# Attention outputs of 12 batches reordered by DMA through device memory instead of by PE transposes, in a decoder layer on 8 cores

## The chip, the cores and the metric

The kernel runs on one Trainium2 chip, on 8 cores. The 128 batches are split evenly: each core computes 16 of them and never talks to another core. The metric is the device time in microseconds of the slowest core, from the first to the last instruction with what lies around them. Each core has TensorE (PE; its weight loads are listed as PEld), VectorE (DVE), ScalarE (ACT), GpSimd (POOL), SyncE (SP), which here only issues DMAs, and 16 DMA engines that all queues share.

## What is computed

For each batch of 128 tokens with 256 features:

```python
x = _layernorm(x + _L0_attn_ref(x, w_qkv, b_qkv, w_out, b_out))
x = _layernorm(x + _L0_xattn_ref(x, ctx, ctx, W_proj, b_proj))
x = _layernorm(x + _L0_ffn_ref(x, gate_w, Wu, Wv, Wo))
# _L0_attn_ref:  q, k, v of x; 16 heads of 16; scores kept where j >= i; softmax; out @ w_out + b_out
# _L0_xattn_ref: q = x, k = v = ctx; 16 heads of 16; scores kept where |i - j| <= 64; y @ W_proj.T + b_proj
# _L0_ffn_ref:   8 experts of width 64, the two with the largest gate logits, silu(u) * v
```

Everything is float32 at the interface.

## The kernel before

One core works on 16 batches `k`. Attention 1 (`i = 0` in the code, self-attention) and attention 2 (`i = 1`, on ctx) go through the same helpers. Buffer names carry the number, so `normed1` is attention 1 and `normed2` is attention 2.

**One attention of one batch.** `scores_of` makes four units of four heads in `bank_s0/1`, `fine_mask` adds the mask, and DVE's `maximum` takes the row maxima from the bank. POOL splits them (`split_maxima`), PE transposes them (`max_transpose`), ACT copies them out, and SP sends them with a small DMA into the stacks (`stack_maxima`). `scores_T` then makes the transposed scores in `bank_t`, ACT takes the exponential into `probs`, POOL masks them, and `weigh` multiplies by the values into `bank_o`, in which each head has a strip of 32 rows: 16 numerators, one denominator, the rest unused. ACT copies the bank to `o_sb` (`sums_out`, L878). PE transposes it in four pieces back into `bank_o` (`tokens`, L678), so that tokens are on the partitions. DVE takes the reciprocal of the 16 denominators of a token (L962) and multiplies (L965), in `normalise`. PE transposes the result in two pieces into `bank_x` (`att_transpose`, L685), ACT copies it to `attT` (`att_out`, L884), and `project` (L697) multiplies by the output weights. Then come the residual, the statistics and the layer norm on DVE with the inverse deviation on POOL.

**The stacks.** q, k, ctx and x1 are each split into three bf16 parts, and the parts are copied by DMA into `stack_q`, `stack_k`, `stack_ctx` and `stack_x` (L449, L506). All of these are issued by SP except those of `stack_k`, which ACT's queue issues.

**The order of work.** Nothing is scheduled at run time. For each engine a table (`SYNC_PLAN`, `TENSOR_PLAN`, `SCALAR_PLAN`, `VECTOR_PLAN`, `GPSIMD_PLAN`) gives every step a turn per batch; `timetable` sorts the steps by turn, and the engine executes them in that order. An engine that has to wait at a step holds up everything behind it. Several batches are in flight at once: `val` and `x1` have four slots, the stacks two to four, `o_sb`, `bank_o` and `attT` of each attention one.

**Warming.** Some turns of PE are two matmuls of zeros into `bank_o` (`warm`, L567), 18 turns in all.

Of the kernel before, what the change touches and what calls it, by code (L numbers as in the profile page):

```python
# [5 lines left out]
ALU = mybir.AluOpType  # L6
# [44 lines left out]
    ("load_ctxT",): (0, 53, 143, 544, 835, 1021, 1238, 1553),  # L51
    ("load_marks",): (1,),
    ("load_xT",): (2, 9, 47, 131, 283, 380, 674, 1159),
    ("load_qkv_weights",): (3,),
    ("load_constants", 3): (10,),
    ("stack_q", 0): (26, 96, 189, 301, 506, 865, 1110, 1400),
    ("stack_q", 1): (35, 107, 208, 317, 523, 874, 1166, 1412),
    ("stack_q", 2): (38, 115, 214, 370, 532, 882, 1173, 1497),
    ("load_constants", 0): (42,),
    ("stack_ctx", 0): (49, 118, 583, 760, 1038, 1303, 1612, 1895),  # L60
    ("stack_ctx", 1): (55, 134, 598, 781, 1050, 1315, 1632, 1910),
    ("stack_ctx", 2): (58, 147, 609, 830, 1059, 1327, 1650, 1929),
    ("load_constants", 1): (63,),
    ("stack_max1",): (90, 139, 206, 246, 378, 466, 569, 686, 859, 1015, 1154, 1278, 1452, 1582, 1723, 1891),
    ("load_x",): (93, 152, 289, 615, 776, 1162, 1283, 1627),
    ("load_ctx",): (156, 230, 470, 665, 1064, 1230, 1343, 1765),
    ("load_constants", 2): (219,),
# [1209 lines left out]
```

## Time and profile before

| | us |
|---|---|
| median of 3 runs (351.38 to 354.4) | 353.16 |
| the profiled execution, its own time | 354.41 |
| its span on the slowest core (core 0) | 352.6 |
| spans of the other cores | 344.4 to 350.4 |
| mean granted TensorE clock, core 0 | 0.964 |

```profile
PE 329.4 (93%) x3752; PEld 262.3 (74%) x3752; DVE 266.5 (76%) x621; ACT 191.0 (54%) x457; POOL 240.7 (68%) x456
```

The line gives busy microseconds, share of the span and number of instructions of each engine. Ends of matmuls are modelled, so the share of PE is higher than the share in which it could not have taken more work.

### The profile page before, as it was taken

The page shows a single profiled execution, that of the slowest core. Times are in us where ns is not written, and L with a number is a line of the kernel's source. Part 1 is how long each engine was busy: PE and PEld are TensorE (multiplying, and loading weights), DVE is VectorE, ACT ScalarE, POOL GpSimd, SP SyncE. Part 2 cuts the span into 40 slices and gives each one's busy share as a digit, 9 for nine tenths or more (in the row PEclk, how much of TensorE's full clock was granted, in tenths as well). Part 3 has the DMA queues.
Part 4 walks back from the last instruction along what each step waited for, and adds up shares of the span by engine and source line. Part 5 has one row for each costly group of instructions (what it writes and reads, how often), then busy time and mean ns, then how long its engine had stood idle before and what let it go on. Part 6 is the DMA issues. An engine that isn't in the chain of part 4 may idle for free.

```text
span 352.6 us, 10600 instructions; the slowest of 8 cores (344.4 to 352.6 us)
## 1 busy us (share of the span) xinstructions
PE 329.4 (93%) x3752; PEld 262.3 (74%) x3752; DVE 266.5 (76%) x621; ACT 191.0 (54%) x457; POOL 240.7 (68%) x456
## 2 busy tenths in 40 slices
PE   8758889799989999999999999999999999999993
PEld 3545767588767788788788888888887878778772
DVE  4965865588768877799786888877788777895674
ACT  2412562766835865655655756455565667446320
POOL 4431985788866997588786878778668776758321
PEclk9985969899999999999999999999999999999999
DMA  5897867564495307532547355042421231101001
GB/s 150 236 233 170 201 176 203 132 177 113 106 212 149 98 4 189 157 93 47 144 132 191 98 165 137 19 127 59 126 76 43 60 94 47 45 5 47 2 15 45
DMA packets 48541, 39.89 MB, mean 113 GB/s; under 512 B 6889, under 2 KB 45929, under 8 KB 48489
## 3 DMA queue, kind: packets, MB, share of 16 engines
q1 hardware_dynamic: 41577, 32.92, 36.3%
q10 hardware_dynamic: 6912, 6.29, 7.1%
q8 instruction: 30, 0.49, 0.6%
q14 instruction: 22, 0.18, 0.2%
HBM read 11.67 MB, written 2.10 MB: 39 GB/s over the span
## 4 chain that ended last, share of the span: by engine, by line
PE 67%; DMA 7%; issue 7%; POOL 6%; SPq 5%; DVE 4%; ACT 3%; ACTq 1%; POOLq 0%; DVEq 0%
PE bank_l L734 10%; PE bank_s L623 8%; PE bank_t L655 7%; PE bank_o L669 6%; PE bank_l L753 6%; PE bank_s L697 4%; PE bank_l L589 4%; PE bank_s L634 4%; PE bank_o L678 4%; PE bank_l L697 3%; DMA stack_q<-part_q 2%; DMA stack_k<-part_k 2%; PE bank_x L685 2%; PE bank_l L602 2%; SPq L449 2%
## 5 line engine op out<-in xcount | busy, mean ns | idle before, releaser
L953 DVE TENSOR_REDUCE negmax<-bank_s 128x4 f32<-128x512 f32 x128 | 85.5, 683 | 23.6 <-PE bank_s L634 21.0
L871 ACT ACTIVATE probs<-bank_t 128x512 f32<-128x512 f32 x128 | 74.8, 597 | 30.6 <-PE bank_o L669 14.8
L1139 POOL TENSOR_SCALAR_AFFINE_SELECT probs<-probs 128x512 f32<-128x512 f32 x64 | 41.9, 664 | 8.1 <-ACT probs L871 7.6
L669 PE MATMUL bank_o<-probs,val 128*32 128x128 f32 x1024 | 40.9, 277 | 0.9 <-POOL probs L1139 0.9
L1144 POOL TENSOR_SCALAR_AFFINE_SELECT probs<-probs 128x256 f32<-128x256 f32 x64 | 28.8, 450 | 17.3 <-ACT probs L871 17.2
L1160 POOL TENSOR_SCALAR vareps<-meanvar 128x1 f32<-128x1 f32 x48 | 12.1, 253 | 34.6 <-DVE meanvar L993 33.9
L623 PE MATMUL bank_s<-stack_k,stack_q 99*128 99x128 bf16 x256 | 26.3, 237 | 7.3 <-DMA stack_k<-part_k 6.5
L753 PE MATMUL bank_l<-wo_sb,hid 128*128 128x256 f32 x128 | 31.2, 386 | 0.7 <-ACT hid L919 0.7
L589 PE MATMUL bank_l<-xT_hl,wqkv_hl 128*128 128x256 f32 x192 | 30.8, 303 | 1.1 <-POOL xT_hl L1183 0.6
L1163 POOL TENSOR_TENSOR rstd<-vareps,mhalf 128x1 f32<-128x1 f32 x48 | 28.2, 587 | 4.0
L669 PEld LDWEIGHTS bank_o<-probs,val 128*32 128x32 f32 x1024 | 25.0, 110 | 5.2 <-issue 2.0
L1146 POOL TENSOR_SCALAR_AFFINE_SELECT probs<-probs 128x256 f32<-128x256 f32 x64 | 28.6, 447 | 0.0
L589 PEld LDWEIGHTS bank_l<-xT_hl,wqkv_hl 128*128 128x128 f32 x192 | 26.0, 201 | 3.5 <-issue 1.9
L623 PEld LDWEIGHTS bank_s<-stack_k,stack_q 99*128 99x128 bf16 x256 | 17.8, 106 | 12.5 <-issue 10.9
L734 PE MATMUL bank_l<-wu_hl,x2T_hl 128*128 128x512 f32 x96 | 26.3, 409 | 0.2 <-DVE z L985 0.2
L753 PEld LDWEIGHTS bank_l<-wo_sb,hid 128*128 128x128 f32 x128 | 23.1, 190 | 4.4 <-ACT hid L919 1.1
L734 PE MATMUL bank_l<-wv_hl,x2T_hl 128*128 128x512 f32 x96 | 26.2, 408 | 0.0
L634 PE MATMUL bank_s<-mask_sb,ident_b 128*32 128x128 bf16 x512 | 26.2, 230 | 0.0
L655 PE MATMUL bank_t<-stack_q,stack_k 101*128 101x128 bf16 x256 | 24.7, 228 | 0.0
L655 PE MATMUL bank_t<-stack_x,stack_ctx 101*128 101x128 bf16 x256 | 23.1, 220 | 1.0 <-DMA stack_x<-negmax_T 1.0
L623 PE MATMUL bank_s<-stack_ctx,stack_x 99*128 99x128 bf16 x256 | 23.3, 219 | 0.5 <-DMA stack_x<-part_x 0.5
L1008 DVE TENSOR_SCALAR x<-z,meanvar,rstd 128x256 f32<-128x256 f32 x32 | 18.6, 584 | 4.6 <-POOL rstd L1163 4.3
(102 smaller groups left out, 761.9 us busy)
## 6 DMA issues: line engine op xcount, KB each, us to landing
stack_q<-part_q SPq DMA_DIRECT2D x48, 128.0 KB, 3.4
stack_k<-part_k ACTq DMA_DIRECT2D x48, 128.0 KB, 3.5
stack_ctx<-part_ctx SPq DMA_DIRECT2D x48, 128.0 KB, 3.0
stack_x<-part_x SPq DMA_DIRECT2D x96, 64.0 KB, 2.1
ctxT_sb<-in_ctxT SPq DMA_DIRECT2D x8, 256.0 KB, 3.4
xT_sb<-in_xT SPq DMA_DIRECT2D x8, 256.0 KB, 3.2
xtok_sb<-in_x SPq DMA_DIRECT2D x8, 256.0 KB, 3.4
ctxtok_sb<-in_ctx_tok SPq DMA_DIRECT2D x8, 256.0 KB, 3.0
```

The costliest lines, as they stand in the source:

```text
L589: mm = pe.matmul(bank_l[b][:, t * 2 * P:(t + 1) * 2 * P], wqkv_hl[:, wp, c, (2 * b + t) * P:(2 * b + t + 1) * P], xT_hl[:, ring, xp, c, :] ...
L623: pe.matmul(bank[:, a * P:(a + 1) * P], stacked_rows(q, slice(0, KS), k, h), stacked_rows(kk, slice(0, KS), k, h), start=True, stop=False, ...
L634: mm = pe.matmul(bank[rows].rearrange("p (a n) -> p a n", a=HPU)[:, :, c:c + MB], ident_b[:, rows], mask_sb[:, i, None, :].broadcast_to([P ...
L655: mm = pe.matmul(bank_t[u % 2][:, a * P:(a + 1) * P], stacked_rows(kk, slice(0, KS + 2), k, h), stacked_rows(q, slice(0, KS + 2), k, h), s ...
L669: mm = pe.matmul(bank_o[VW * a:VW * a + VW, u * P:(u + 1) * P], val[:, k % 4, HPU * u + a, :], probs[:, u, a, :], start=True, stop=True, t ...
L734: mm = pe.matmul(bank_l[n][:], x2T_hl[:, k % 2, xp, c, :], (wu_hl, wv_hl)[n][:, wp, c, :], start=(m == 0), stop=(m == len(PRODUCTS) - 1))
L753: mm = pe.matmul(bank_l[0][:, 0:D], hid[:, k % 2, f, :], wo_sb[:, f, :], start=(f == 0), stop=(f == FT - 1))
L871: act.activation(probs[:, u].rearrange("p a n -> p (a n)"), bank_t[u % 2][:], ACT.Exp, scale=SCALE).then_inc(exped[i], 1)
L953: dve.tensor_reduce(negmax[i][:, HPU * u:HPU * (u + 1)], bank_s[u % 2][:].rearrange("p (a n) -> p a n", a=HPU), AX_X, ALU.max, negate=True ...
L1139: pool.affine_select(out=pr, in_=pr, compare_op=ALU.is_ge, fill=0.0, base=0, pattern=[[0, HPU], [-1, P]], channel_multiplier=1).then_inc(m ...
L1144: pool.affine_select(out=hi, in_=hi, compare_op=ALU.is_ge, fill=0.0, base=0, pattern=[[0, HPU], [-1, W]], channel_multiplier=1)
L1146: pool.affine_select(out=lo, in_=lo, compare_op=ALU.is_ge, fill=0.0, base=W, pattern=[[0, HPU], [1, W]], channel_multiplier=-1).then_inc(m ...
```

## The change

Batches 0, 1, 14 and 15 (`BY_PE`) keep the way through PE. For the 12 batches 2 to 13 (`BY_DMA`), in both attentions, which makes 24 cases:

- `tokens` (four PE transposes), `att_transpose` (two) and `att_out` (one ACT copy) are dropped.
- After ACT's copy to `o_sb`, SP issues `spill`: 256 KB from `o_sb` to a tensor in device memory. It waits for `o_out`.
- Later SP issues `gather`, two DMAs of 128 KB back: the numerators to `attT`, and the denominators, each row repeated for 16 partitions, to `att`. It waits until the spill has landed (`spilled`) and until `attT` is free (`proj_psum`).
- DVE takes the reciprocal of `att`, now 128x256 and in SBUF, and multiplies `attT` by it in place. `project` waits for `normed` directly.
- `bank_o` is free again after ACT's copy (`o_out`) instead of after the normalisation; `o_sb` is free when the spill has landed instead of after the transposes.

The features come out in another order, so `w_out`, `w_proj` and `b_v` are loaded in that order, in five and five DMAs where there were three and four, and `normalise` of the four other batches writes in that order.

Beside that, the three DMAs of part 0 of each `stack_k` (24 in all) go from ACT's queue to SP's. The other 24 stay with ACT. All five plans have new numbers, and there are 29 `warm` turns instead of 18.

```diff
+            def spill(i, k):
+                n = before(BY_DMA, k)
+                sp.wait_ge(o_out[i], k + 1)
+                wait(sp, gathered[i], 32 * (n - 1))
+                sp.dma_start(spill_o[i].ap()[n % 2].rearrange("g p n -> p g n"),
+                             o_sb[:].rearrange("p (g u) n -> p g (u n)", g=2)).then_inc(spilled[i], 16)
+            def gather(i, k):
+                n = before(BY_DMA, k)
+                sp.wait_ge(spilled[i], 16 * (n + 1))
+                wait(sp, proj_psum[i], k)
+                rows = spill_o[i].ap()[n % 2].rearrange("g (a v) n -> (g a) v n", v=VW)
+                sp.dma_start(attT[i][:].rearrange("p t n -> p (t n)"), rows[:, 0:HD]).then_inc(gathered[i], 16)
+                sp.dma_start(att[i][:].rearrange("p h d -> p (h d)"),
+                             rows[:, HD:HD + 1].broadcast_to([2 * HPU, HD, KT * P])).then_inc(gathered[i], 16)
...
+                elif step == "stack_k":
+                    stack_q_or_k(sp, 2 * p + 1, which[0])
...
-                    reader["o"] = normed[i], k + 1
+                    reader["o"] = (normed if k in BY_PE else o_out)[i], k + 1
...
-                pe.wait_ge(attT_out[i], k + 1)
+                if k in BY_PE:
+                    pe.wait_ge(attT_out[i], before(BY_PE, k) + 1)
+                else:
+                    pe.wait_ge(normed[i], k + 1)
...
-                    used["o_sb"] = tok_psum[i], k + 1
+                    if k in BY_PE:
+                        used["o_sb"] = tok_psum[i], before(BY_PE, k) + 1
+                    else:
+                        used["o_sb"] = spilled[i], 16 * (before(BY_DMA, k) + 1)
...
+                if k in BY_DMA:
+                    dve.wait_ge(gathered[i], 32 * (before(BY_DMA, k) + 1))
+                    num, den = attT[i][:].rearrange("p t n -> p (t n)"), att[i][:].rearrange("p h d -> p (h d)")
+                    dve.reciprocal(den, den).then_inc(recip_done[i], 1)
+                    dve.wait_ge(recip_done[i], k + 1)
+                    dve.tensor_tensor(num, num, den, ALU.mult).then_inc(normed[i], 1)
+                    return
```

Of the plans, two lines of SP's (a place in the tuple is a batch, `None` where the step isn't taken):

```diff
+    ("spill", 0): (None, None, 340, 397, 459, 607, 670, 796, 1038, 1159, 1341, 1475, 1527, 1692, None, None),
+    ("gather", 0): (None, None, 387, 441, 500, 639, 721, 831, 1070, 1189, 1383, 1513, 1581, 1720, None, None),
```

**DVE's order, in the middle of the program.** Before, around two normalisations (`RECIPROCAL` and the `TENSOR_TENSOR` behind it):

```order
L962 RECIPROCAL rden<-bank_o 128x16 [waits normed2,tok_psum2]
L965 TENSOR_TENSOR att<-bank_o,rden 128x256 [waits attT_psum2,recip_done2]
L953 TENSOR_REDUCE negmax<-bank_s 128x4 [waits max_lo2,scores2]
L985 TENSOR_TENSOR z<-bank_l,x 128x256 [waits y_psum]
L1008 TENSOR_SCALAR x<-z,meanvar,rstd 128x256 [waits rstd_out2]
L1008 TENSOR_SCALAR x<-z,meanvar,rstd 128x256 [waits rstd_out1,summed2]
L953 TENSOR_REDUCE negmax<-bank_s 128x4 [waits scores2]
L962 RECIPROCAL rden<-bank_o 128x16 [waits normed1,tok_psum1]
L965 TENSOR_TENSOR att<-bank_o,rden 128x256 [waits attT_psum1,recip_done1]
```

And in the changed kernel, around one of the 24:

```order
L1129 SCALAR_TENSOR_TENSOR uv<-uv,bank_l 128x512 [waits tanh_out]
L1015 RECIPROCAL att<-att 128x256 [waits gathered1]
L1017 TENSOR_TENSOR attT<-attT,att 128x256 [waits recip_done1]
L1101 TENSOR_TENSOR gate<-share 128x8 [waits gate_step]
L1135 TENSOR_TENSOR uv<-uv,bank_l 128x512 [waits v_psum2,silu_out]
L1006 TENSOR_REDUCE negmax<-bank_s 128x4 [waits max_lo2,scores2]
L1006 TENSOR_REDUCE negmax<-bank_s 128x4 [waits scores2]
```

The pair of instructions stands in the same kind of place, with maxima of scores behind it; its reciprocal has grown from 128x16 to 128x256 elements and now waits for a DMA.

**PE's order, at the projection of attention 1 of batch 5.** Before, PE transposed the outputs (L685) and, twelve rows later, projected (L697). The rows around the projection were:

```order
L655 MATMUL bank_t<-stack_x,stack_ctx 128x128 [waits exped2]
L655 MATMUL bank_t<-stack_x,stack_ctx 128x128 x3
L697 MATMUL bank_s<-wout_sb,attT 128x256 [waits maxed1,attT_out1]
L697 MATMUL bank_s<-wout_sb,attT 128x256
L655 MATMUL bank_t<-stack_x,stack_ctx 128x128 [waits exped2]
L655 MATMUL bank_t<-stack_x,stack_ctx 128x128 x3
```

In the changed kernel:

```order
L771 MATMUL bank_x<-gatew_sb,x2T 128x8
L702 MATMUL bank_t<-stack_q,stack_k 128x128 [waits exped1]
L702 MATMUL bank_t<-stack_q,stack_k 128x128 x3
L747 MATMUL bank_s<-wout_sb,attT 128x256 [waits maxed2,normed1]
L747 MATMUL bank_s<-wout_sb,attT 128x256
L784 MATMUL bank_l<-wv_hl,x2T_hl 128x512 [waits qk_rest,wuv_ready]
L784 MATMUL bank_l<-wv_hl,x2T_hl 128x512 x5
L784 MATMUL bank_l<-wu_hl,x2T_hl 128x512 [waits silu_out,x2T_lower]
```

The transposes are gone, and the projection waits for DVE's multiplication itself (`normed1`), with the experts' matmuls behind it.

**SP's order, in the same part of the program.** Before:

```order
L506 DMA stack_x<-part_x 16x8x256 [waits part3_x1,scoresT2]
L449 DMA stack_ctx<-part_ctx 16x8x512 [waits part3_ctx,scoresT2]
L532 DMA ctxT_sb<-in_ctxT 128x512 [waits part3_ctx]
L512 DMA stack_q<-negmax_T 2x16x128 [waits maxT_out1,scoresT1]
L549 DMA out<-y_sb 128x256 [waits ln_out3]
L449 DMA stack_q<-part_q 16x8x512 [waits qk_head,scoresT1]
L449 DMA stack_q<-part_q 16x8x512 x2
```

In the changed kernel:

```order
L543 DMA spill_o<-o_sb 128x2x256 [waits o_out2]
L552 DMA attT<-spill_o 128x1x256 [waits proj_psum1,spilled1]
L553 DMA att<-spill_o 128x1x256
L529 DMA stack_x<-part_x 16x8x256 [waits part3_x1,scoresT2]
L569 DMA xtok_sb<-in_x 128x2x256 [waits summed1]
L535 DMA stack_x<-negmax_T 2x16x128 [waits maxT_out2]
L467 DMA stack_q<-part_q 16x8x512 [waits qk_head,scoresT1]
L467 DMA stack_q<-part_q 16x8x512 x2
L552 DMA attT<-spill_o 128x1x256 [waits proj_psum2,spilled2]
L553 DMA att<-spill_o 128x1x256
L467 DMA stack_k<-part_k 16x8x512 [waits qk_head,scoresT1]
L467 DMA stack_k<-part_k 16x8x512 x2
```

Spills, gathers and the first part of k now stand between the stacks and the maxima (`negmax_T`), and a gather holds the queue until its spill has landed.

## Rows read from the trace of the kernel before

**Rows 1.** The page: its chain of work that ended last, by engine.

```profile
PE 67%; DMA 7%; issue 7%; POOL 6%; SPq 5%; DVE 4%; ACT 3%; ACTq 1%; POOLq 0%; DVEq 0%
```

**Rows 2.** Busy us of each engine (x instructions), PE clock, DMA share, GB/s, by stretch.

```profile
30.00:60.00 30.00, 26.54 (x283) 20.97 (x282) 21.24 (x34) 13.69 (x29) 19.34 (x25) 0.77 0.72 179
60.00:330.00 270.00, 264.65 (x3280) 215.71 (x3281) 212.45 (x526) 163.23 (x397) 203.73 (x407) 0.99 0.39 103
150.00:180.00 30.00, 30.00 (x371) 24.68 (x370) 26.45 (x68) 18.39 (x44) 23.61 (x49) 1.00 0.38 97
```

**Rows 3.** Who waited for whom on DVE: us in total, times, longest.

```profile
DVE negmax L953 <- PE bank_s L634: 21.0, 33, 3.8
DVE z L985 <- PE bank_s L697: 10.3, 11, 2.1
DVE rden L962 <- PE bank_o L678: 6.0, 8, 1.9
```

**Rows 4.** Order of time, PE alone: start, us, what; transposes and what follows them.

```profile
185.20 0.66 PE L678 MATMUL bank_o<-ident_f,o_sb 128*128 128x128 f32 x4
185.69 0.39 PE L655 MATMUL bank_t<-stack_x,stack_ctx 101*128 101x128 bf16 x4
...
197.80 0.38 PE L685 MATMUL bank_x<-ident_f,att 128*128 128x128 f32 x2
198.11 0.23 PE L642 MATMUL bank_s<-ident_b,negmax_hl 128*32 128x128 bf16 x1
```

**Rows 5.** Groups by line and shape: count, busy us in all, mean ns.

```profile
L678 PE MATMUL bank_o<-ident_f,o_sb 128*128 128x128 f32 x128 | 20.2, 281 | 0.4 <-ACT o_sb L878 0.3
L685 PE MATMUL bank_x<-ident_f,att 128*128 128x128 f32 x64 | 13.4, 291 | 2.2 <-DVE rest_x L1057 2.0 <-DVE att L965 0.2
```

**Rows 6.** Single lines on DVE: ns min/median/max, first and last start.

```profile
L962 DVE RECIPROCAL rden<-bank_o x32: 222/248/259, 51.1 to 327.6; 128x16 f32<-128x16 f32 x32
L965 DVE TENSOR_TENSOR att<-bank_o,rden x32: 423/424/426, 51.4 to 327.9; 128x256 f32<-128x256 f32 x32
L1072 DVE TENSOR_TENSOR uv<-uv,bank_l x16: 673/686/689, 120.3 to 342.7; 128x512 f32<-128x512 f32 x16
L1020 DVE MATCH_VALUE_LOAD topi<-top,bank_x x16: 65/82/92, 108.5 to 341.4; 128x8 f32 x16
```

**Rows 7.** The same view for DMA issues: ns min/median/max on the issuing queue.

```profile
L512 SPq DMA_DIRECT2D stack_x<-negmax_T x16: 656/659/677, 77.3 to 317.1; - x16
L506 SPq DMA_DIRECT2D stack_x<-part_x x96: 546/593/1592, 64.3 to 307.1; - x96
L449 SPq DMA_DIRECT2D stack_ctx<-part_ctx x48: 546/594/1679, 18.9 to 287.4; - x48
L549 SPq DMA_DIRECT2D out<-y_sb x16: 332/397/637, 143.7 to 350.5; - x16
```

**Rows 8.** DMA issues of the page: count, KB each, median us from issue to landing.

```profile
stack_ctx<-part_ctx SPq DMA_DIRECT2D x48, 128.0 KB, 3.0
xtok_sb<-in_x SPq DMA_DIRECT2D x8, 256.0 KB, 3.4
out<-y_sb SPq DMA_DIRECT2D x16, 128.0 KB, 1.8
```

**Rows 9.** Order of time, SP's queue alone, 92 to 101 us.

```profile
92.57 4.13 SPq L506 DMA_DIRECT2D stack_x<-part_x  x5
96.81 1.84 SPq L449 DMA_DIRECT2D stack_q<-part_q  x3
98.70 0.66 SPq L512 DMA_DIRECT2D stack_x<-negmax_T  x1
99.46 1.90 SPq L449 DMA_DIRECT2D stack_q<-part_q  x3
```

**Rows 10.** Who waited for whom on PE, first 70 us.

```profile
PE bank_s L623 <- DMA stack_k<-part_k: 6.5, 2, 4.8
```

More of the change, by code:

```diff
@@ new lines @@
+    ("load_qkv_weights",): (1,),
+    ("load_marks",): (2,),
+    ("load_ctxT",): (3, 94, 158, 433, 800, 1000, 1224, 1536),
+    ("load_constants", 3): (5,),
+    ("load_constants", 0): (19,),
+    ("stack_q", 0): (27, 56, 182, 346, 550, 752, 1161, 1394),
+    ("stack_q", 1): (32, 97, 211, 362, 576, 782, 1196, 1420),
+    ("stack_q", 2): (37, 103, 231, 372, 587, 828, 1201, 1430),
+    ("stack_k", 0): (38, 110, 219, 375, 564, 775, 1118, 1456),
+    ("load_ctx",): (48, 176, 245, 463, 650, 898, 1228, 1810),
@@ new lines @@
+    ("gather", 0): (None, None, 387, 441, 500, 639, 721, 831, 1070, 1189, 1383, 1513, 1581, 1720, None, None),
+    ("stack_max2",): (393, 429, 627, 749, 887, 986, 1149, 1264, 1451, 1525, 1613, 1745, 1901, 1984, 2050, 2120),
+    ("spill", 1): (None, None, 712, 855, 963, 1100, 1268, 1416, 1565, 1635, 1775, 1886, 1988, 2044, None, None),
+    ("gather", 1): (None, None, 767, 903, 995, 1134, 1295, 1467, 1605, 1670, 1806, 1917, 2006, 2066, None, None),
+    ("store",): (964, 1029, 1130, 1283, 1302, 1530, 1782, 1874, 1939, 2055, 2122, 2170, 2226, 2255, 2262, 2268),
@@ L246, in timetable, with before @@
     numbers = [(turn, step, n * n_batches // len(turns)) for step, turns in plan.items()
-               for n, turn in enumerate(turns)]
+               for n, turn in enumerate(turns) if turn is not None]
     return [(step, k) for _, step, k in sorted(numbers)]
+def before(batches, k):
+    return len([b for b in batches if b < k])
 def wait(engine, semaphore, count):
@@ L261, in decoder_layer @@
     assert NB % 4 == 0
-    CONSTANTS = (3, 3, 4, 3)
+    BY_PE = (0, 1, NB - 2, NB - 1)
+    BY_DMA = tuple(k for k in range(NB) if k not in BY_PE)
+    CONSTANTS = (3, 5, 5, 3)
+    H = P // 2
     with ExitStack() as ctx:
@@ L491, in load_constants @@
                 for dst, src in loads:
-                    sp.dma_start(dst, src).then_inc(consts_in[n], 16)
+                    with nc.allow_non_contiguous_dma(reason="four bytes a row, once"):
+                        sp.dma_start(dst, src).then_inc(consts_in[n], 16)
             def stack_ctx(p, part_no):
@@ L542, in _ @@
                     stack_x1(k, which[0])
+                elif step == "spill":
+                    spill(which[0], k)
+                elif step == "gather":
+                    gather(which[0], k)
                 elif step == "stack_max1":
@@ L687, in att_transpose @@
                 mm.then_inc(attT_psum[i], 1)
-                reader["x"] = attT_out[i], k + 1
+                reader["x"] = attT_out[i], before(BY_PE, k) + 1
             def project(i, k):
@@ L963, in normalise @@
                 dve.wait_ge(recip_done[i], k + 1)
-                wait(dve, attT_psum[i], k)
-                dve.tensor_tensor(att[i][:], heads[:, :, 0:HD],
-                                  rden[i][:, :, None].broadcast_to([P, HEADS, HD]), ALU.mult)\
+                wait(dve, attT_psum[i], n)
+                order = "p (g t a) d -> p g t a d"
+                dve.tensor_tensor(att[i][:].rearrange("p (t g a) d -> p g t a d", t=KT, g=2),
+                                  heads[:, :, 0:HD].rearrange(order, g=2, t=KT),
+                                  rden[i][:, :, None].broadcast_to([P, HEADS, HD]).rearrange(order, g=2, t=KT),
+                                  ALU.mult)\
                     .then_inc(normed[i], 1)
```

358 lines of the change are left out of this document (178 added, 180 removed), and 13 rows, old and new, of tables (SCALAR_PLAN, SYNC_PLAN).

## The prediction

> **What bounds the kernel now.** I read the chain of work that ended last first, then busy time by stretch, then who waited for whom. In the chain the reader is to see that PE holds two thirds and that the rest is spread: DMA 7%, SP's queue 5%, DVE 4% [rows 1]. PE is the bound, but one that is coupled to the others. By stretch, from 60 to 330 us, PE is busy 264.65 of 270 us, DVE 212.45 (79%), POOL 203.73 [rows 2]. So PE has no visible room, and the next engine is DVE with 57.5 us of idle time in that stretch. The best 30 us of DVE (150 to 180) show 26.45 us of work, 88% [rows 2]. Its idle time is mostly waiting for PE: 21.0 us for scores, 10.3 us for projections, 6.0 us for the transposed outputs [rows 3]. These waits would shrink if PE got faster. What DVE could not do is take much more work: at 57.5 us idle of 270, some 45 us more would fill it to over 95%.
>
> **PE: what is removed.** The transposes of `o_sb` take the time from one start to the next group's start, since the listed ends overlap what follows: 185.20 to 185.69, 0.49 us for four [rows 4]. The two of `att` take 197.80 to 198.11, 0.31 us [rows 4]; half of the four's 0.49 would be 0.25. I take 0.26 us, nearer to the second, since the transposes are alike. That is 0.75 us per case and 24 x 0.75 = 18 us of PE. The upper bound is the busy time: (20.2 + 13.4) / 32 = 1.05 us per case, 25 us [rows 5]. In a stretch in which PE is 98% busy this would all come off the time, if nothing else filled its place. ACT loses 24 copies (`att_out`), which matters to nobody at 60% busy in the middle stretch [rows 2]. The earlier release of `bank_o` removes a wait of PE that is not in the longest rows; I give it nothing.
>
> **DVE: what is added.** The multiplication stays at 256 elements: 424 ns before from PSUM [rows 6], and I take the same 0.42 us from SBUF. The reciprocal goes from 16 to 256 elements per partition. No row shows a wide one, so I bound it. The plain two-input operations take 424 ns for 256 elements and 686 ns for 512 [rows 6]: 1.02 ns for an element and 162 ns fixed. A reciprocal of 16 elements at this rate would take 162 + 16 = 178 ns, but its median is 248 ns, and never less than 222 [rows 6]. So it pays more per element than they do. With the same 162 ns fixed, it is (248 - 162) / 16 = 5.4 ns per element, and 256 elements take 1.54 us. With the fixed part of the shortest DVE instruction here, 82 ns [rows 6], it is 10.4 ns, and 2.74 us. The lowest end is that the excess of 70 ns is fixed and not per element: then it takes 0.42 to 0.5 us. The row is nearest to a fixed part between 82 and 162 ns; at 122 ns the rate is 7.9 ns and the instruction takes 2.14 us, which I use.
>
 The trace agrees in so far as 16 elements cost 70 ns more than an addition would; it shows no wide reciprocal.
>
> Per case DVE has 2.14 + 0.42 - 0.25 - 0.42 = 1.89 us more, 24 x 1.89 = 45.4 us in all. The 24 cases lie between about 55 and 320 us, so they fall nearly wholly in the stretch of 60 to 330 us: 212.5 + 45.4 = 257.9 us of DVE work in 270 us, 95.5%.
>
> **What is queued behind it.** In DVE's order the maxima of scores stand behind the wide reciprocal; PE waits for them before it writes `bank_s` again, and `bank_s` has two buffers. In PE's order the projection stands a few groups behind, waits for `normed` and has the experts' matmuls behind it. So a reciprocal that is 1.9 us longer is not only load; it holds PE directly, in up to 24 places. Nothing in either queue is there to hide it but the few matmul groups between.
>
> **SP's queue and the DMAs.** SP's issues cost 0.59 us for the stacks, 0.66 for the maxima, 0.40 for a store [rows 7]. Added are 24 of `stack_k` at 0.59 (14 us) and 24 spills and 48 gathers, which no row shows; between 0.40 and 0.66 I take 0.5 (36 us), 50 us in all. The present issues are 32 x 0.66 + 192 x 0.593 + some 64 loads, stores and constants at 0.45, so 164 us. 214 us of 353 is not a bound, but bursts lie on the path already: from 92.57 to 101.36 us SP issues twelve back to back [rows 9]. SP's queue holds 5% of the chain, 17.6 us of its 164, 11% [rows 1]; at the same share 50 us more cost 5 us. A transfer of 256 KB lands in 3.4 us, the 128 KB stacks in 3.0, a 128 KB store in 1.8 [rows 8]. So o_sb to `attT` takes about 3.4 + 3.0 + 3 x 0.6 = 8.2 us where the transposes and ACT's copy took about 2. The traffic is 24 x 0.52 = 12.6 MB more, some 47 GB/s over the stretch on top of 103 at a share of 0.39 [rows 2]; a share of 0.57 is no bound. I take this latency as covered, since several batches are in flight.
>
> **The start.** PE waits 6.5 us, once 4.8 us, for `stack_k` in the first 70 us [rows 10], and from 30 to 60 us the granted clock is 0.77 [rows 2]. Part 0 of k is now queued behind six issues of q on SP, and eleven more `warm` turns fill waits. The gain lies between nothing and 4.8 us, a loss of 2 us is as possible; I take nothing.
>
> **The sum.** With DVE as the bound of the middle stretch, its length is its work divided by the share that it can reach. Before, the best 30 us were at 88%, with PE as the bound. As the bound itself it should do better, but an order that makes it wait for gathers and scores won't allow 100%. I choose 92%: 257.9 / 0.92 = 280 us, 10 us more than 270. The 18 us of PE then buy nothing, and SP's 5 us are mostly hidden below DVE. 354.4 + 10 = 364.7 us on the profiled execution; that one is 1.2 us above the median of the runs shown, so 363.5, say **364 us**. At 88% the stretch is 293 us and the time 376; at 95.5% nothing is lost and it stays at 353. With 2.74 us for the reciprocal it is 24 x 0.6 = 14 us of work more, and 379 us at 92%.
>
> **The rivals.**
> 1. *The reciprocal is short (0.42 to 0.5 us).* Then DVE gains only some 4 us of work, PE loses its 18 us, SP's bursts give 5 back: 354.4 - 18 + 5 - 1.2 = 340 us, faster. For it speaks that each other DVE row costs about 1 ns per element; against it the 70 ns of the narrow one. Chance 0.18.
> 2. *It is long but at the low bound (1.54 us).* DVE has 24 x 1.29 = 31 us more, 243.5 us; at 92% that is 265 us, 5 less than now, and SP takes 5 back: 353 us, the same. Chance 0.14.
> 3. *The way through device memory is late.* The 6 us and more that each case takes longer is not covered, and PE stands at the projection. What decides is the uncovered part: 0.75 us per case eats PE's gain. With 1.5 us uncovered it is 354.4 - 18 + 24 x 1.5 - 1.2 = 371 us, whatever the reciprocal takes. For it: a gather waits in SP's queue for its spill, ahead of the maxima and of `stack_x`. Against it: SP's queue and PE's order leave other work between. Chance 0.13.
>
> **How the numbers follow.** My forecast, DVE as the bound and 364 us, has 0.55. Slower by over 1% are it and rival 3, 0.68; within 1% is rival 2, 0.14; faster is rival 1, 0.18. One per cent is about what a measurement of this kernel can tell from no change. Cases of both signs hold much of the chance, so: the forecast's own range is 357 to 379, and the whole range is 346 to 384, which leaves about 0.1 below (a short reciprocal) and less than 0.1 above (a long one and late gathers together).
>
> **What would show it.** The row of the wide `RECIPROCAL` says most: 2.1 us is my step, under 0.6 rival 1, 1.5 rival 2. With it DVE's busy time should be near 312 us and over 90% in the middle stretch, DVE should hold far more of the chain than 4%, and PE should wait for `bank_s` and at the projection for DVE's `attT`. The transposes should have taken about 18 us from PE. If PE's waits at the projection are for DVE while DVE itself waits for the DMA of `attT`, it is rival 3. The prediction is wrong if DVE reaches 96% and more as the bound, or if the narrow reciprocal's excess is a fixed cost.

## The result, and the profile after

| | before | changed |
|---|---|---|
| median of 4 runs | 353.31 us | 379.31 us |
| range of the runs | 351.38 to 354.4 | 375.01 to 383.3 |
| ratio, 95% interval | | 1.0653 (1.0599 to 1.0706) |
| the profiled execution, its own time | 354.41 us | 375.01 us |

The change makes the kernel 6.5% slower, 23 us. The forecast was slower too, but by 3.1%; the time lies within the whole range and at the end of the forecast's own. The median of the changed kernel holds disturbed runs that the ratio leaves out, so times worked out below are a ratio by the 353.2 us of before: 376.3 us here.

From the page of the changed kernel: busy us of each engine (share of the span, instructions), then the chain that ended last by engine and by line.

```profile
PE 325.5 (87%) x3630; PEld 249.3 (67%) x3630; DVE 297.8 (80%) x621; ACT 184.4 (49%) x433; POOL 235.8 (63%) x456
...
PE 36%; DVE 19%; SPq 17%; DMA 12%; issue 9%; POOL 3%; ACT 2%; POOLq 0%; DVEq 0%; ACTq 0%
DVE att L1015 8%; PE bank_l L784 6%; SPq L467 6%; DMA att<-spill_o 6%; SPq L529 5%; DVE negmax L1006 4%; PE bank_s L670 4%; PE bank_t L702 4%; PE bank_l L803 3%; PE bank_l L636 3%; PE bank_s L747 3%; DMA stack_x<-part_x 3%; PE bank_o L716 3%; PE bank_l L747 3%; PE bank_s L681 2%
```

Against [rows 1], PE's share of the chain fell from 67% to 36%. It did not go to one successor: DVE rose from 4% to 19%, SP's queue from 5% to 17%, the DMAs from 7% to 12%. By stretch, with the columns of [rows 2]:

```profile
30.00:60.00 30.00, 26.00 (x301) 20.20 (x299) 21.80 (x38) 17.07 (x40) 22.18 (x32) 0.94 0.83 216
60.00:330.00 270.00, 239.07 (x2912) 185.64 (x2910) 223.37 (x471) 143.26 (x340) 184.78 (x372) 0.97 0.52 144
150.00:180.00 30.00, 27.96 (x352) 21.56 (x352) 28.33 (x62) 19.08 (x47) 22.78 (x45) 1.00 0.56 153
```

From 60 to 330 us PE is busy 239.07 us where it was 264.65 [rows 2], and DVE 223.37, which is 83% and not the 92% of the forecast. No engine is full in this stretch, though DVE reaches 94% in the best 30 us. The DMA share went from 0.39 to 0.52. The two new instructions of DVE and the three new DMAs of SP, each from the view of its line (ns min/median/max, first and last start):

```profile
L1015 DVE RECIPROCAL att<-att x24: 1717/1746/1753, 84.8 to 331.8; 128x256 f32<-128x256 f32 x24
L1017 DVE TENSOR_TENSOR attT<-attT,att x24: 424/444/978, 86.6 to 333.6; 128x256 f32<-128x256 f32 x24
...
L543 SPq DMA_DIRECT2D spill_o<-o_sb x24: 360/379/1235, 70.0 to 323.8; - x24
L552 SPq DMA_DIRECT2D attT<-spill_o x24: 603/659/689, 78.0 to 326.7; - x24
L553 SPq DMA_DIRECT2D att<-spill_o x24: 575/626/657, 78.8 to 327.4; - x24
```

The wide reciprocal takes 1.75 us. Three groups of the page show who now waits (after the bar: busy us, mean ns, then idle time before and who ended it), and the view of the projection's line shows what ended its waits, weight loads and matmuls added up (us, times):

```profile
L1015 DVE RECIPROCAL att<-att 128x256 f32<-128x256 f32 x24 | 41.8, 1744 | 8.8 <-DMA att<-spill_o 8.8
L670 PE MATMUL bank_s<-stack_ctx,stack_x 99*128 99x128 bf16 x256 | 25.3, 226 | 9.4 <-DMA stack_x<-part_x 6.6
L747 PE MATMUL bank_l<-wproj_sb,attT 128*128 128x256 f32 x64 | 17.8, 401 | 9.0 <-DVE attT L1017 7.4
...
  DVE attT L1017: 28.8, 29
  DVE negmax L1006: 7.0, 5
```

PE waits at the projection for DVE's product and in the scores for `stack_x`. The second wait is the one that the sum had nothing for: it was 0.5 us before, as this group of the kernel before shows. The 28.8 us count the weight loads and the matmuls behind them; the idle time before matmuls alone is 7.4 + 2.3 = 9.7 us.

```profile
L623 PE MATMUL bank_s<-stack_ctx,stack_x 99*128 99x128 bf16 x256 | 23.3, 219 | 0.5 <-DMA stack_x<-part_x 0.5
```

One stretch of the chain of the changed kernel, in order of time (start us, us, what):

```profile
170.51 0.45 SPq L529
...
172.30 1.21 SPq L596
...
173.60 0.70 SPq L535
...
174.40 2.77 DMA spill_o<-o_sb
177.19 0.66 SPq L552
...
177.89 4.69 DMA att<-spill_o
182.61 1.76 DVE att L1015
184.39 0.04 DVE attT L1017
```

Here the way through device memory itself is the chain: SP's issues, 2.77 us of spill, 4.69 us of gather, then 1.76 us of reciprocal. From this view alone it looks as if late data were the cause. The experiments say otherwise.

### The profile page after: what moved, and what is told of

Read it like the earlier page. It is cut to its first block, busy times and chain, and to the rows that moved or that the text cites. A ratio compares the mean times of both kernels' runs of the same rounds, so it can differ in the third digit from the quotient of the medians.

```text
span 373.2 us, 10355 instructions; the slowest of 8 cores (367.5 to 373.2 us)
## 1 busy us (share of the span) xinstructions
PE 325.5 (87%) x3630; PEld 249.3 (67%) x3630; DVE 297.8 (80%) x621; ACT 184.4 (49%) x433; POOL 235.8 (63%) x456
## 4 chain that ended last, share of the span: by engine, by line
PE 36%; DVE 19%; SPq 17%; DMA 12%; issue 9%; POOL 3%; ACT 2%; POOLq 0%; DVEq 0%; ACTq 0%
DVE att L1015 8%; PE bank_l L784 6%; SPq L467 6%; DMA att<-spill_o 6%; SPq L529 5%; DVE negmax L1006 4%; PE bank_s L670 4%; PE bank_t L702 4%; PE bank_l L803 3%; PE bank_l L636 3%; PE bank_s L747 3%; DMA stack_x<-part_x 3%; PE bank_o L716 3%; PE bank_l L747 3%; PE bank_s L681 2%
## 5 line engine op out<-in xcount | busy, mean ns | idle before, releaser
L1015 DVE RECIPROCAL att<-att 128x256 f32<-128x256 f32 x24 | 41.8, 1744 | 8.8 <-DMA att<-spill_o 8.8
L716 PE MATMUL bank_o<-probs,val 128*32 128x128 f32 x1024 | 43.7, 279 | 1.7 <-POOL probs L1202 1.7
L1207 POOL TENSOR_SCALAR_AFFINE_SELECT probs<-probs 128x256 f32<-128x256 f32 x64 | 28.0, 437 | 19.7 <-ACT probs L921 19.6
L1223 POOL TENSOR_SCALAR vareps<-meanvar 128x1 f32<-128x1 f32 x48 | 11.3, 235 | 38.3 <-DVE meanvar L1056 38.2
L670 PE MATMUL bank_s<-stack_ctx,stack_x 99*128 99x128 bf16 x256 | 25.3, 226 | 9.4 <-DMA stack_x<-part_x 6.6
L784 PE MATMUL bank_l<-wu_hl,x2T_hl 128*128 128x512 f32 x96 | 28.9, 440 | 0.3 <-DVE z L1048 0.3
L681 PE MATMUL bank_s<-mask_sb,ident_b 128*32 128x128 bf16 x512 | 28.6, 230 | 0.0
L1209 POOL TENSOR_SCALAR_AFFINE_SELECT probs<-probs 128x256 f32<-128x256 f32 x64 | 27.9, 436 | 0.0
L670 PEld LDWEIGHTS bank_s<-stack_ctx,stack_x 99*128 99x128 bf16 x256 | 16.9, 100 | 15.5 <-DMA stack_x<-part_x 7.9
L670 PE MATMUL bank_s<-stack_k,stack_q 99*128 99x128 bf16 x256 | 24.8, 224 | 2.6 <-DVE negmax L1006 1.2
L747 PE MATMUL bank_s<-wout_sb,attT 128*128 128x256 f32 x64 | 18.4, 411 | 9.4 <-DVE negmax L1006 7.0
L747 PE MATMUL bank_l<-wproj_sb,attT 128*128 128x256 f32 x64 | 17.8, 401 | 9.0 <-DVE attT L1017 7.4
```

The lines of the kernel that those rows point to most:

```text
L670: pe.matmul(bank[:, a * P:(a + 1) * P], stacked_rows(q, slice(0, KS), k, h), stacked_rows(kk, slice(0, KS), k, h), start=True, stop=False, ...
L681: mm = pe.matmul(bank[rows].rearrange("p (a n) -> p a n", a=HPU)[:, :, c:c + MB], ident_b[:, rows], mask_sb[:, i, None, :].broadcast_to([P ...
L716: mm = pe.matmul(bank_o[VW * a:VW * a + VW, u * P:(u + 1) * P], val[:, k % 4, HPU * u + a, :], probs[:, u, a, :], start=True, stop=True, t ...
L747: mm = pe.matmul(bank[:, 0:D], attT[i][:, t, :], w[:, t, :], start=(t == 0), stop=(t == KT - 1))
L784: mm = pe.matmul(bank_l[n][:], x2T_hl[:, k % 2, xp, c, :], (wu_hl, wv_hl)[n][:, wp, c, :], start=(m == 0), stop=(m == len(PRODUCTS) - 1))
L1015: dve.reciprocal(den, den).then_inc(recip_done[i], 1)
```

## Experiments

Two groups of causes had to be told apart: the wide reciprocal on DVE, and the spills and gathers. Each was taken out of the changed kernel, alone and together, and each was put into the kernel before.

### Out of the changed kernel

**e1: the reciprocal alone made narrow.** The other 240 elements stay undivided.

```diff
-                    dve.reciprocal(den, den).then_inc(recip_done[i], 1)
+                    dve.reciprocal(den[:, 0:16], den[:, 0:16]).then_inc(recip_done[i], 1)
```

> The changed kernel, with the reciprocal of the 24 cases taken of 16 of the 256 elements only, so the other 240 stay undivided: that part of the computation is left out. Everything else (spills, gathers, multiplication, orders) stays. It takes 24 x 1.5 us = 36 us off DVE. Theory D (the wide reciprocal's time on DVE is the loss): 345 to 355 us, no slower than before. Theory Q (SP's longer queue and the way through device memory are the loss): 365 to 375 us, little better than the changed kernel. Theory P (the new orders as such are the loss): 365 to 375 too.

Measured: 1.0247 (1.0148 to 1.0346), 361.9 us.

**e8: the spills and gathers taken out, the wide reciprocal kept.** The steps `spill` and `gather` are dropped and DVE waits for ACT's copy:

```diff
-                    dve.wait_ge(gathered[i], 32 * (before(BY_DMA, k) + 1))
+                    dve.wait_ge(o_out[i], k + 1)
+                    wait(dve, proj_psum[i], k)
```

> The changed kernel without the 24 spills and 48 gathers: DVE waits for ACT's copy instead of the gather and works on what stands in its tiles, so the reordering is left out. The wide reciprocal, the orders and k's part 0 on SP stay. Theory Q: the time falls to 345 to 355 us. Theory D: it stays at 368 to 376 us, since DVE's load is the same.

Measured: 1.0366 (1.0332 to 1.0399), 366.1 us. e1 and e8 both lie between the ranges of their expectations, so neither load is the whole loss. e8 and e9 also drop the rule that ACT may not overwrite `o_sb` before the spill has landed; ACT waited for that 1.6 us in all in the changed kernel, so it is a small part of what e8 gains.

**e9: both, the diffs of e1 and e8 together.**

> The changed kernel with both taken away: no spills and gathers (the reordering is left out), and the reciprocal of 16 of 256 elements only. What stays are the new orders, k's part 0 on SP, and PE without the transposes of the 24 cases. If the loss is the sum of reciprocal (14 us alone) and DMAs (11 us alone) and nothing else, this is 376 - 25 = 351 us, with PE's saved 18 us not to be seen, since the new orders cost them. If the two losses overlap: 356 to 362 us. If PE's saving shows once both are gone: 335 to 342 us.

Measured: 0.968 (0.9657 to 0.9702), 341.9 us. Its stretch from 60 to 330 us and its chain:

```profile
60.00:330.00 270.00, 263.86 (x3182) 209.52 (x3181) 221.07 (x550) 158.01 (x377) 203.61 (x408) 0.99 0.37 100
...
PE 71%; SPq 7%; issue 6%; POOL 5%; DVE 5%; DMA 3%; ACT 1%; POOLq 0%; ACTq 0%; DVEq 0%
```

With neither load PE is the bound again (98% busy) and the kernel is 11.3 us faster than before: a good part of PE's saving is real. PE is busy 317.5 us in all, 11.9 less than before. On this floor of 341.9 us the reciprocal adds 24.2 us (e8), the spills and gathers add 20.0 us (e1), and both together 34.4 us (the changed kernel), so 9.8 us of the two overlap, give or take some 4 by the intervals. DVE is as busy in this fastest kernel, 221.07 us of 270, as in the changed one, 223.37, and is no bound there: its share says nothing about whether it sets the end. A part of what each load costs comes as slower matmuls: from 60 to 330 us the granted clock is 0.99 in e9 and 0.97 in e1, e8 and the changed kernel, and PE's busy time in all goes from 317.5 us to 322.5, 325.0 and 325.5.

What the projection waited for, in the same view of its line, in e8, e1 and e9:

```profile
  DVE attT L995: 27.6, 29
```

```profile
  DVE attT L1017: 6.7, 7
```

```profile
  DVE attT L995: 0.2, 1
```

Without any spill or gather (e8) PE still waits 27.6 us for the product, as long as in the changed kernel (28.8); with the DMAs and a narrow reciprocal (e1) it waits 6.7. Before matmuls alone it is 10.2, 9.7 and 1.8 us (e8, changed, e1). So this wait is made by the wide reciprocal, not by the data.

**e7: does the lateness of the data cost?** All DMAs stay, but the gathers land in tiles that nobody reads, and DVE waits for `o_out` and `proj_psum` as in e8.

```diff
-                sp.dma_start(attT[i][:].rearrange("p t n -> p (t n)"), rows[:, 0:HD]).then_inc(gathered[i], 16)
-                sp.dma_start(att[i][:].rearrange("p h d -> p (h d)"),
+                wait(sp, gathered[i], 32 * n)
+                sp.dma_start(landing[i][:, 0], rows[:, 0:HD]).then_inc(gathered[i], 16)
+                sp.dma_start(landing[i][:, 1],
```

> The changed kernel with spills, gathers and their waits on SP as they are, but the gathers land in tiles that nobody reads, and DVE waits for ACT's copy and the last projection instead of the gather: the reordering is left out. Only the lateness of the data is gone; SP's issues, its waits for landings and the traffic stay. If the DMAs cost by the lateness of the data (rival 3 of the prediction): 366 us, as without any DMA. If they cost by SP's queue: 372 to 377 us, no change to the changed kernel.

Measured: 1.0597 (1.0514 to 1.0679), against 1.0653 (1.0599 to 1.0706) of the changed kernel. The difference is 2.0 us, and the intervals leave between nothing and some 5. So DVE's 8.8 us of waiting for `att`, and the 6% (22 us) of the chain that `DMA att<-spill_o` holds, are worth far less than they look.

### Into the kernel before

**e3: the wide reciprocal alone**, in the 24 cases ahead of the narrow one, with a result that nobody reads.

```diff
+                if 2 <= k <= NB - 3:
+                    dve.reciprocal(wide[:], ones_w[:])
                 dve.reciprocal(rden[i][:], heads[:, :, HD]).then_inc(recip_done[i], 1)
```

> The kernel before, complete, with one more DVE instruction in the 24 cases, a reciprocal of 216 elements from a tile of ones, ahead of the narrow reciprocal: 146 + 216 x 6.24 ns = 1.5 us, the same DVE time as the change adds, without any new DMA and in the old orders. Theory D: the time goes up by most of what the change cost, to 368 to 378 us. Theories Q and P: DVE had 57 us of idle time in the middle and takes it, 353 to 360 us.

Measured: 1.0565 (1.0532 to 1.0598), +20.0 us. Its new line and its stretch:

```profile
L967 DVE RECIPROCAL wide<-ones_w x24: 1470/1495/1504, 70.5 to 322.5; 128x216 f32<-128x216 f32 x24
```

```profile
60.00:330.00 270.00, 250.88 (x3110) 201.89 (x3111) 232.88 (x514) 154.41 (x375) 190.24 (x378) 0.99 0.37 99
```

24 x 1.495 = 35.9 us of new DVE work met 57.5 us of idle time [rows 2] and still cost 20.0 us, 56% of it. DVE is at 86% in the stretch, not full. What stands behind the reciprocal in DVE's queue, the product and the maxima, comes later, and PE waits for it (us, times, longest). PE's waits for the product `att` were 0.2 us before; all its listed waits for DVE go from 5.2 to 13.0 us.

```profile
PE bank_x L687 <- DVE att L971: 2.4, 3, 1.5
PE bank_s L625 <- DVE negmax L957: 1.8, 2, 1.0
PE bank_s L644 <- DVE negmax L957: 1.7, 5, 0.8
```

**e10: the spills and gathers alone**, as pure load. The same number of DMAs of the same size and form, with the spill behind ACT's copy and the gather behind the spill's landing; nobody reads what they bring, and the PE transposes stay.

```diff
+                sp.dma_start(spill_o[i].ap()[n % 2].rearrange("g p n -> p g n"), load[:]).then_inc(spilled[i], 16)
...
+                sp.wait_ge(spilled[i], 16 * (n + 1))
+                wait(sp, gathered[i], 32 * n)
+                rows = spill_o[i].ap()[n % 2].rearrange("g (a v) n -> (g a) v n", v=VW)
+                sp.dma_start(landing[i][:, 0], rows[:, 0:HD]).then_inc(gathered[i], 16)
+                sp.dma_start(landing[i][:, 1],
+                             rows[:, HD:HD + 1].broadcast_to([2 * HPU, HD, KT * P])).then_inc(gathered[i], 16)
```

> The kernel before, complete, with the 24 spills and 48 gathers added to SP's queue as a pure load: from a constant tile to device memory and back to tiles that nobody reads, at turns behind ACT's copy as in the changed kernel, each gather waiting for its spill to land. No compute instruction waits for them. If SP's queue and the traffic cost by themselves: 358 to 365 us. If only the lateness of the data costs: 353 to 355 us.

Measured: 1.0416 (1.0383 to 1.045), +14.7 us, with no compute work but a tile set once at the start, and nothing that waits for the data. That is 2.9 us above the upper end of its expectation. Two variants, e12 and e13, say which part of the DMAs does it; e15 adds the reciprocal.

**e12: the same, with 16 elements of each row instead of 256.**

```diff
-                sp.dma_start(landing[i][:, 0], rows[:, 0:HD]).then_inc(gathered[i], 16)
+                sp.dma_start(landing[i][:, 0, 0:16], rows[:, 0:HD, 0:16]).then_inc(gathered[i], 16)
```

(and so in the spill and the other gather)

> The kernel before with the same 72 added DMAs as a pure load (369 us, 16 more than before), but each moves only 16 of the 256 elements of every row: the same number of instructions, rows and waits in SP's queue, a sixteenth of the bytes. If the traffic is what costs (DMA share 0.52 in the middle instead of 0.39): 353 to 357 us. If SP's issue time and its holds cost: 364 to 369 us.

Measured: 1.0194 (1.0128 to 1.026), +6.9 us. The stretch, e12 and then e10:

```profile
60.00:330.00 270.00, 260.38 (x3247) 211.45 (x3248) 209.20 (x514) 161.57 (x394) 200.30 (x401) 0.99 0.41 104
```

```profile
60.00:330.00 270.00, 253.30 (x3114) 205.00 (x3115) 202.85 (x491) 153.39 (x375) 191.18 (x380) 0.97 0.52 145
```

And who PE's matmuls waited for, e12 and then e10:

```profile
L680 PE MATMUL bank_t<-stack_x,stack_ctx 101*128 101x128 bf16 x256 | 23.1, 220 | 1.6 <-DMA stack_x<-negmax_T 1.6
L648 PE MATMUL bank_s<-stack_ctx,stack_x 99*128 99x128 bf16 x256 | 23.3, 219 | 4.8 <-DMA stack_x<-part_x 3.9
```

```profile
L680 PE MATMUL bank_t<-stack_x,stack_ctx 101*128 101x128 bf16 x256 | 23.9, 225 | 8.8 <-DMA stack_x<-negmax_T 8.7
L648 PE MATMUL bank_s<-stack_ctx,stack_x 99*128 99x128 bf16 x256 | 23.3, 219 | 4.3 <-DMA stack_x<-part_x 4.3
```

The issues and rows are as many in both, the bytes are not: 6.9 us of the 14.7 remain with the small rows, 7.8 us come with the bytes. The 6.9 us hold more than issue time: the spill keeps SP's queue until ACT has copied `o_sb`, 13.4 us in all in e12 (6.6 in the changed kernel), and no run takes this wait out. PE's wait for the parts of x1 is there with the small rows already (3.9 us, 0.5 before); the one for the small DMA of the maxima grows with the bytes, from 1.6 to 8.7 us. A share of 0.52 is far from full, and yet PE waits longer for its transfers. A part of the 7.8 us is slower matmuls: the granted clock of the stretch is 0.97 in e10 and 0.99 in e12, and PE's busy time in all is 333.9 us, where it is 328.6 in e12 and 329.4 before.

**e13: the same as e10 without the wait for the spill.** Both gathers read `x` and don't wait for the spill; the spill's own wait for ACT's copy stays.

```diff
-                sp.wait_ge(spilled[i], 16 * (n + 1))
...
+                sp.dma_start(landing[i][:, 0], x[k]).then_inc(gathered[i], 16)
```

> The same load in full size, but the gathers read from the input x instead of the spilled tensor, so SP doesn't wait until a spill has landed. Issue time and traffic stay, the hold is gone. If the hold is what costs: 353 to 358 us. If issue time or traffic costs: 364 to 369 us.

Measured: 1.0414 (1.033 to 1.0498), as e10. That a gather stops SP's queue until the spill has landed costs nothing that shows; the intervals leave room for some 3 us. With the same bytes as in e10, PE here waits 6.5 us for the parts of x1 and 3.6 for the maxima: which transfer is late isn't the same in the two profiles, while the two waits stay long together (10.1 and 13.0 us, 5.5 in e12).

**e15: e10 with a wide reciprocal as in e3.**

```diff
+                if 2 <= k <= NB - 3:
+                    dve.wait_ge(load_set, 1)
+                    dve.reciprocal(wide[:], load[:, 0, 0:216])
```

> The kernel before, complete, with both loads: the reciprocal of 216 elements in the 24 cases (19.6 us alone) and the 72 DMAs (15.6 us alone). If they add: 388 us. If one hides below the other: 370 to 378 us. The changed kernel has the same two loads and PE's saving on top, so its 376 us would be 12 us below this if the saving still counts.

Measured: 1.076 (1.0684 to 1.0836), +26.8 us, where e3 and e10 alone add up to 34.7: an overlap of 7.9 (give or take 3), as among e1, e8 and e9.

The idle time before PE's matmuls, added up from the waits of each profile by what ended them, goes with the two loads (us; weight loads aren't in it, so it doesn't add up to the losses):

| | for DVE | for DMAs |
|---|---|---|
| before | 5.2 | 8.0 |
| e3, wide reciprocal | 13.0 | 6.6 |
| e12, small DMAs | 5.1 | 11.4 |
| e13, DMAs without the wait for the spill | 5.8 | 16.5 |
| e10, DMAs | 5.4 | 18.0 |
| e15, both | 11.0 | 14.1 |
| e9, new orders, neither load | 4.3 | 4.5 |
| e8, wide reciprocal | 24.0 | 5.4 |
| e1, DMAs | 9.3 | 12.5 |
| changed kernel, both | 25.6 | 9.2 |

### The k stacks and the orders

**e2: in the changed kernel, part 0 of k back in ACT's queue.**

```diff
-    ("stack_k", 0): (38, 110, 219, 375, 564, 775, 1118, 1456),
+    ("stack_k", 0): (38.5, 110.5, 219.5, 375.5, 564.5, 775.5, 1118.5, 1456.5),
```

(the first line in SP's plan, the second in ACT's)

> The changed kernel, complete, with the 24 DMAs of part 0 of k back in ACT's queue at the turns that they have on SP. It takes 14 us of issue off SP's queue. If SP's queue is what costs: 3 to 6 us faster than the changed kernel, 370 us. If not: the same, 375 us.

Measured: 1.0895 (1.0846 to 1.0945), 8.5 us slower than the changed kernel, although SP is rid of 24 issues of 0.6 us; neither of the two expectations. The profiles show where: PE has done 426 matmuls by 60 us where the changed kernel has done 464, and 1394 by 150 us where it has done 1467. From there on both do 9.7 a us, so the loss lies in the first 150 us.

**e11: in the kernel before, part 0 of k on SP.**

```diff
-    ("stack_k", 0): (30, 69, 204, 326, 517, 784, 1129, 1411),
+    ('stack_k', 0): (30.5, 69.5, 204.5, 326.5, 517.5, 784.5, 1129.5, 1411.5),
```

(out of ACT's plan, into SP's)

> The kernel before, complete, with the second part of the change alone: the 24 DMAs of part 0 of k in SP's queue at the turns that they had on ACT. Taking this part back from the changed kernel cost it 8 us (376 to 384). If the move helps by itself: 348 to 351 us, faster than before. If it only helps where ACT is late: 353 us. If SP's queue is what hurts: 354 to 358 us.

Measured: 1.008 (1.005 to 1.011), 2.8 us slower. The same move is a small loss in the old orders and a gain of 8.5 us in the new ones. The Trainium skill ("DMA: Bandwidth & Descriptors", "Issuing engines are not separate DMA queues") says that DMAs started by different engines share the same 16 DMA engines, so that a second issuing engine saves only the time to initiate them, usually small beside the DMA itself. 24 issues of 0.6 us would be 14 us at most by it, hidden or not; in e2 that relief comes with a loss, so the place in ACT's queue costs more than the issue on SP. These runs don't show which instruction of ACT is then late.

**e4: the new orders with all 16 batches through PE.**

```diff
+    BY_PE = (0, 1, 2, 3, 4, 5, 6, 7, 8, 9, 10, 11, 12, 13, 14, 15)
+    BY_DMA = tuple(k for k in range(NB) if k not in BY_PE)
```

> The changed kernel with all 16 batches on the way through PE, in the new orders: no spill or gather, narrow reciprocal; transposes, normalisation and ACT's copy of the 24 cases are put at turns soon behind ACT's copy of the bank, projections stay where the new orders have them, part 0 of k stays on SP. Theory P (the orders): 370 us and more. Theories D and Q: 350 to 358 us, as before.

Measured: 1.0306 (1.0278 to 1.0335), +10.8 us. The turns of the 24 cases' transposes, normalisations and copies had to be put in by hand, so this is an upper bound of what the new orders cost by themselves and not their price. Its 364.0 us lie between the ranges of the expectation. Against e9, which has the same orders without these steps, it is 22.1 us slower, and PE is busy 337.3 us in all where it is 317.5 in e9. The 18 us of PE are of that size, but the hand-placed steps are in it too.

## Why the prediction was right in direction and wrong in size

1. **PE loses 18 us.** Its effect is there, but smaller: without the two loads, e9 is 11.3 us (10.5 to 12.1) faster than before, and PE's busy time in all is 11.9 us less. In the changed kernel itself it fell by 3.9 us only, from 329.4 to 325.5, though the rows of the transposes went from 33.6 us [rows 5] to 8.5; 3.0 us of the rest are the added `warm` turns (12.4 to 15.4). How much of the missing 7 us is the new orders isn't settled, since e4 only bounds them.
2. **"The 18 us of PE then buy nothing."** Nearly so: e15, which keeps all transposes and has both loads, is at 1.076 (1.0684 to 1.0836), and the changed kernel at 1.0653 (1.0599 to 1.0706). The difference is 3.8 us, and the intervals leave between almost nothing and 7. The two kernels also differ in their orders and in the k stacks, so this isn't the price of the transposes alone.
3. **The wide reciprocal takes 2.14 us.** Too long by a fifth. Through the 16 elements of e1 (mean 248 ns) and the 256 here (1746 ns) the rate is 1498 / 240 = 6.24 ns per element and 148 ns fixed. The 216 elements of e3 fit it: 148 + 216 x 6.24 = 1496 ns, measured 1495.
4. **DVE as a bound, at a reachable share of 92%, costs 10 us.** The kernel of this sum, with PE's saving and the wide reciprocal and without the DMAs, is e8: 12.9 us (11.7 to 14.1) slower than before. So the size was nearly met, and by luck, since two sizes were off in opposite directions: the work was 36 us and not 45, which at 92% gives (212.5 + 36) / 0.92 = 270 us and so nothing, and DVE reached 86% (233.21 us of 270) and not 92%. The mechanism of the sum, a full DVE, was not found: the row that was to be over 90% shows 83% in the changed kernel. What was found is the hold on PE that the text named beside it and gave no price. Alone the reciprocal costs 20.0 us in the old orders and 24.2 in the new, with DVE at 86% both times.
5. **"SP's 5 us are mostly hidden below DVE", and the traffic is "no bound".** This is the step that failed. The sum gave the spills and gathers nothing on top of the reciprocal, and they cost 10.2 us there (376.3 of the changed kernel against 366.1 of e8), most of the 12.8 us between the forecast 363.5 and 376.3. Alone they cost 14.7 us in the old orders and 20.0 in the new. The issue time was nearly right: a gather takes 0.66 and 0.63 us, a spill 0.38, 24 x 1.67 = 40 us in all where 36 was taken. Its price was not: SP's queue holds 17% of the chain where it held 5%. Of the 14.7 us, 6.9 stay without the bytes (e12: issues, rows, and SP's waits for ACT's copy), and 7.8 come with the bytes, to which the sum gave nothing because 0.57 was not full.
6. **The latency of some 8 us is covered.** Right within what can be told: e7, which doesn't wait for the data, is 2.0 us faster, with room for nothing and for some 5. Rival 3, late data with PE standing at the projection, had a near time (371) for a reason that falls: e8 has no data to wait for and PE's same wait.
7. **Rival 2 (1.54 us, 353 us, the same)** had nearly the right length of the reciprocal, and a time 23 us too low: it too counted on DVE filling up, and gave the DMAs 5 us. Rival 1 falls with the 1.75 us. The aside that at a share of 88% the time is 376 us meets the measured number, but not its cause: it has no DMAs in it.
8. **The start.** PE's wait for `stack_k` went from 6.5 us [rows 10] to 1.1, and the granted clock from 30 to 60 us from 0.77 [rows 2] to 0.94. Both kernels' `warm` matmuls left out, PE is 46 matmuls ahead of the kernel before at 60 us (406 against 360) and level with it at 100 us (872 against 876), with a granted clock of 0.87 from 60 to 100 us: the gain was lost again. In e9 some 20 of them are left at 100 us, about 1.6 us of its 11.3. It isn't the move of the k stacks that brings the gain: e11 has it in the old orders, and there PE still waits 5.8 us for `stack_k` at a granted clock of 0.78 from 30 to 60 us.

The size came out of 10 us for everything, where reciprocal and DMAs together add 34.4 us to a kernel that is 11.3 us better off: 353.2 - 11.3 + 34.4 = 376.3.

What stays open: through which steps the DMAs delay PE (the waits for the maxima and for `stack_x` are where it is seen, not why these transfers are late), what SP's waits for ACT's copy cost, the price of the new orders by themselves, and which instruction is late when the k stacks change queues. No complete version that was run beats the kernel before; e9 is faster, but leaves out the reordering and most of the division.

## What to carry to other kernels

Cost an instruction added to a coupled kernel by what is queued behind it and who waits for that, not by the idle time of its engine: 36 us of work into 57 us of idle time cost 20 us. Count added DMAs even when the queue and the DMA engines have room, since 72 more DMAs with 12.6 MB at a share of 0.39 cost 15 to 20 us here, about half of it even without the bytes. When two loads are added, measure each alone and both: their costs overlapped by 8 to 10 us, and a wait that stood high in the chain (late gathers) was worth 2 us when it was taken away, and hardly more than 5 by the intervals.

## What the runs showed of the hardware

- DVE's reciprocal in float32 costs 6.24 ns per element of a partition and 148 ns fixed, from 16, 216 and 256 elements (248, 1495, 1746 ns); the two-input operations cost 1.02 ns per element [rows 6].
- SP takes 0.38 us to issue a spill of 256 KB and 0.66 and 0.63 us to issue a gather of 128 KB. With 16 elements a row in e12 a gather takes the same, so the issue doesn't go by the bytes:

```profile
L531 SPq DMA_DIRECT2D landing<-spill_o x24: 584/653/952, 74.5 to 313.3; - x24
L532 SPq DMA_DIRECT2D landing<-spill_o x24: 583/631/852, 75.2 to 314.0; - x24
```

- A DMA share that rises from 0.41 to 0.52 (104 to 145 GB/s) goes with 64 KB pieces of `stack_x` that land in a median of 2.4 us where it was 2.2 (count, KB each, median us to landing, e12 and then e10). The longest landing time among all DMAs to `stack_x` is 4.5 us in e12 and 4.7 in e10, 3.8 before, so the time of a single transfer doesn't explain how much longer PE waits.

```profile
stack_x<-part_x SPq DMA_DIRECT2D x96, 64.0 KB, 2.2
```

```profile
stack_x<-part_x SPq DMA_DIRECT2D x96, 64.0 KB, 2.4
```
